# A cross-attention and feed-forward kernel: softmax normalisation chain first in the SyncE slots, opening q and k loads on ScalarE's queue, first loads in halves, transpose pieces later

## The diff under test

In every slot SyncE now issues the steps of the normalisation chain before anything else of that slot, and one to two slots earlier than before (spread in slot 2, store of the reciprocals in 4, reload in 5, results in 11, where 3, 6, 7 and 13 stood). VectorE takes the reciprocals two slots earlier, GpSimd multiplies three slots earlier and ScalarE rounds two slots earlier. T pieces stand behind a third of V; the X piece of the second half goes from slot 20 to 22. In the last opening segment ScalarE's queue issues the q and k loads, and V comes before N. The first context and k weight loads are issued before the start-up semaphore increments, in two halves, and are split in halves. At the end the residual loads come behind the denominators' reload, and `tail_rows` goes to slot 31. The diff, cut (the old `load_k`, `load_q` and first splits, which are moved or replaced, are left out):

```diff
     6: [("K", 0, 3)], 7: [("V", 0, 0, 0), ("whole", 0)],
-    8: [("T", 0)], 9: [("V", 0, 0, 1), ("V", 0, 0, 2)],
+    8: [("V", 0, 0, 1)], 9: [("V", 0, 0, 2), ("T", 0)],
     10: [("F", 0)], 11: [("V", 0, 1, 0), ("V", 0, 1, 1)],
     12: [("X", 0)], 13: [("out", 0), ("load_xr", 1), ("load_x", 1), ("V", 0, 1, 2), ("split", 1)],
     14: [("O", 1, 0)], 15: [("O", 1, 1), ("O", 1, 2)],
     16: [("K", 1, 0)], 17: [("load_raw", 2), ("K", 1, 1), ("quant", 1), ("stats", 1)],
     18: [("K", 1, 2)], 19: [("V", 1, 0, 0), ("apply", 1), ("whole", 1)],
-    20: [("T", 1), ("X", 1)], 21: [("V", 1, 0, 1)],
-    22: [("K", 1, 3)], 23: [("V", 1, 0, 2)],
+    20: [("K", 1, 3)], 21: [("V", 1, 0, 1), ("T", 1)],
+    22: [("X", 1)], 23: [("V", 1, 0, 2)],
 }
...
-    30: [("out", 1), ("tail_rows",), ("V", 1, 1, 1)], 31: [("V", 1, 1, 2), ("split", 2), ("flag",)],
+    30: [("out", 1), ("V", 1, 1, 1)], 31: [("tail_rows",), ("V", 1, 1, 2), ("split", 2), ("flag",)],
...
         10: [("K", 1, 0)], 11: [("K", 1, 1)], 12: [("K", 1, 2)], 13: [("K", 1, 3)],
-        14: [("V", 1, 0)], 15: [("N",), ("bound",), ("V", 1, 1), ("flag",)],
+        14: [("V", 1, 0)], 15: [("V", 1, 1), ("N",), ("bound",), ("flag",)],
...
-                if t < TAIL:
-                    power(t)
-                if t == 1:
+                if t == 0:
 
                     end = Counter(sems, len(SEGMENTS) - 1)
                     normalise(end, 0)
                     normalised_hi(end, 0)
                     normalised_lo(end, 0)
+                if t < TAIL:
+                    power(t)
                 if t >= 2:
                     add(t - 2)
...
+        def load_k(eng, j, quarter):
+
+            src = k_parts[j, :, :, quarter * 4 * P:(quarter + 1) * 4 * P]
+            for part in range(2):
+                for twice in range(2):
+                    at = 64 * twice + 32 * part
+                    eng.dma_start(k_stack[at:at + DH, quarter, :, :].bitcast(F32),
+                                 src[part].rearrange("(h d) t -> d h t", d=DH)).then_inc(sems[f"k_loaded{quarter}"], 16)
+
+        def load_q(eng, j, qb):
+
+            src = q_parts[j, :, :, qb * QB:(qb + 1) * QB]
+            for r in range(4):
+                eng.dma_start(q_stack[DH * r:DH * r + DH, qb, :, :].bitcast(F32),
+                             src[r // 2].rearrange("(h d) t -> d h t", d=DH)).then_inc(sems[f"q_loaded{qb}"], 16)
...
+            staging = {w: probs[:, i, :, :] for i, w in enumerate("kvqo")}
+
+            def load_weight(w, src):
+                sp.dma_start(staging[w], src).then_inc(w_loaded[w], 16)
+
+            for n, chunks in enumerate(CHUNKS):
+                sp.dma_start(raw[:, chunks, :], ctxT[0, :, chunks, 0:CTX_HALF]).then_inc(first_raw[n], 16)
+                sp.dma_start(staging["k"][:, chunks, :], wkT[:, chunks, :]).then_inc(first_wk[n], 16)
             for n in names:
                 sp.sem_inc(sems[n], CREDIT)
-            staging = {w: probs[:, i, :, :] for i, w in enumerate("kvqo")}
-
-            def load_weight(w, src):
-                sp.dma_start(staging[w], src).then_inc(w_loaded[w], 16)
-
-            sp.dma_start(raw[:, :, :], ctxT[0, :, :, 0:CTX_HALF]).then_inc(sems["raw_loaded0"], 16)
-            load_weight("k", wkT)
+            sp.sem_inc(sems["raw_loaded0"], 16)
...
                 j = b * G + c
                 seen_hi = stage = seen_v = 0
                 for slot in range(STEPS):
+                    for first, k, on in ((0, 0, seg.prev), (KT, 1, seg.b)):
+                        if not on:
+                            continue
+                        if slot == first + 2:
+                            ct.wait_alone(sp, "denoms_copied", k)
+                            sp.dma_start(den_c[:, :], denoms[0:P:DH, :]).then_inc(sems["denoms_spread"], 16)
+                        if slot == first + 4:
+                            ct.wait_alone(sp, "recips_ready", k)
+                            sp.dma_start(recip_row.rearrange("h (a j) -> (h a) j", j=G * QB // P), recip_c[:, :]).then_inc(sems["recips_stored"], 16)
+                        if slot == first + 5:
+                            ct.wait_alone(sp, "recips_stored", 16 * k)
+                            sp.dma_start(denoms[:, :], recip_row[:, None, :].broadcast_to((G, DH, QB))) \
+                                .then_inc(sems["recips_loaded"], 16)
+                        if slot == first + 11:
+                            ct.wait_alone(sp, "attn_split", k)
+                            jo = j + k - 1
+                            qo = (1 - k) * QB
+                            for part, src in ((0, o_hi.bitcast(F32)), (1, sums[:, :])):
+                                sp.dma_start(o_parts[jo if k == 0 else j, part, :, qo:qo + QB], src).then_inc(sems["o_stored"], 16)
+                    if not seg.b and seg.prev and slot in (5, 6):
+                        load_residuals(sp, ct, slot - 5)
                     for p in seg.at(slot):
...
                     if seg.s == FIRST_B - 1:
-                        if slot == 3:
-                            all_parts_stored(ct)
-                            load_q(0, 0)
-                        if slot in (5, 7, 9):
-                            load_k(0, (slot - 5) // 2)
...
-                    for first, k, on in ((0, 0, seg.prev), (KT, 1, seg.b)):
-                        if not on:
-                            continue
-                        if slot == first + 3:
-                            ct.wait_alone(sp, "denoms_copied", k)
-                            sp.dma_start(den_c[:, :], denoms[0:P:DH, :]).then_inc(sems["denoms_spread"], 16)
-                        if slot == first + 6:
-                            ct.wait_alone(sp, "recips_ready", k)
-                            sp.dma_start(recip_row.rearrange("h (a j) -> (h a) j", j=G * QB // P), recip_c[:, :]).then_inc(sems["recips_stored"], 16)
-                        if slot == first + 7:
-                            ct.wait_alone(sp, "recips_stored", 16 * k)
-                            sp.dma_start(denoms[:, :], recip_row[:, None, :].broadcast_to((G, DH, QB))) \
-                                .then_inc(sems["recips_loaded"], 16)
-                        if slot == first + (13 if seg.b else 11):
-                            ct.wait_alone(sp, "attn_split", k)
-                            jo = j + k - 1
-                            qo = (1 - k) * QB
-                            for part, src in ((0, o_hi.bitcast(F32)), (1, sums[:, :])):
-                                sp.dma_start(o_parts[jo if k == 0 else j, part, :, qo:qo + QB], src).then_inc(sems["o_stored"], 16)
...
-                if s == len(SEGMENTS) - 1:
-                    load_residuals(sp, ct, 0)
-                    load_residuals(sp, ct, 1)
...
+                    if by_chunk and n in (0, len(todo) // 2):
+                        pe.wait_ge(first_ctx_split, 2 * n // len(todo) + 1)
+                        pe.wait_ge(first_wk_split, 2 * n // len(todo) + 1)
...
+            for n, chunks in enumerate(CHUNKS):
+                act.wait_ge(first_raw[n], 16)
+                nc.scalar.copy(ctx_hi[:, chunks, :], raw[:, chunks, :]).then_inc(first_ctx_hi, 1)
+                act.wait_ge(first_wk[n], 16)
+                nc.scalar.copy(w_hi["k"][:, chunks, :], probs[:, 0, chunks, :]).then_inc(first_wk_hi, 1)
+            act.sem_inc(w_hi_done, 1)
+            act.sem_inc(sems["ctx_hi_done"], 1)
...
+                        if seg.s == FIRST_B - 1 and even in (4, 6, 8, 10):
+                            if even == 4:
+                                for n in range(4):
+                                    for part in ("hi", "lo"):
+                                        ct.wait(act, f"{part}_stored{n}", 0)
+                                load_q(act, 0, 0)
+                            else:
+                                load_k(act, 0, even // 2 - 3)
...
-                        if on and seg.b and even == first + 10:
+                        if on and seg.b and even == first + 8:
                             ct.wait(act, "attn_normed", k)
                             nc.scalar.copy(o_hi, sums[:, :]).then_inc(sems["attn_hi"], 1)
...
+            for n, chunks in enumerate(CHUNKS):
+                dve.wait_ge(first_ctx_hi, n + 1)
+                nc.vector.tensor_tensor(ctx_lo[:, chunks, :], raw[:, chunks, :], ctx_hi[:, chunks, :].bitcast(F32), ALU.subtract).then_inc(first_ctx_split, 1)
+                dve.wait_ge(first_wk_hi, n + 1)
+                nc.vector.tensor_tensor(w_lo["k"][:, chunks, :], probs[:, 0, chunks, :], w_hi["k"][:, chunks, :].bitcast(F32), ALU.subtract) \
+                    .then_inc(first_wk_split, 1)
+            dve.wait_ge(first_ctx_split, 2)
+            dve.sem_inc(sems["ctx_split"], 1)
+            dve.wait_ge(first_wk_split, 2)
+            dve.sem_inc(w_done, 1)
...
                     for first, k, on in ((0, 0, seg.prev), (KT, 1, seg.b)):
-                        if on and even == first + 4:
```

(40 more changed lines are left out.)

## The program it belongs to

```python
x = x + attention(layernorm(x), ctx, ctx, mask, W_q, W_k, W_v, W_o)   # 16 heads of 32
x = x + ffn(layernorm(x), rhs)
# x: (4, 1024, 512); ctx: (4, 2048, 512), float32; the mask is all ones, over query rows
# attention: softmax over 2048 keys, scores clipped to [-50, 50], exp, sum, divide; then @ W_o.T
# ffn: rows of lhs and columns of rhs quantised to int8 by their absolute maximum,
#      (int8 @ int8) * lhs_scale * rhs_scale
```

## Baseline

| | us |
|---|---|
| median of 3 runs (lowest, highest) | 1904.02 (1899.14, 1912.62) |
| profiled execution: its time, its span | 1900.09, 1898.2 |
| PE busy | 1762.8 (93%) |
| DVE busy, ACT busy | 1348.2 (71%), 1310.4 (69%) |
| mean granted TensorE clock | 0.981 of full speed |
| first matmul starts at | 15.90 |
| PE busy in 0 to 16 / 125 to 150 / 1835 to 1898 | 0.10 / 15.48 / 39.00 |
| PE busy in 1140 to 1156 / 1156 to 1176 / 1212 to 1252 | 16.00 / 16.57 / 39.88 |
| granted clock in 1156 to 1176 / 1176 to 1212 / 1212 to 1252 | 0.99 / 0.96 / 1.00 |

### Profiler output for the unedited kernel

The page is one execution under the profiler, slowest core; times in us unless marked ns, Lnnn a source line. Parts: engine busy times, 40 slices in busy tenths (PEclk is TensorE's granted clock), DMA queues, the critical chain, the costliest instruction groups (busy, mean ns, idle before and its releaser), DMA issues.

```text
span 1898.2 us, 30520 instructions
## 1 busy us (share of the span) xinstructions
PE 1762.8 (93%) x10845; PEld 1007.4 (53%) x10872; DVE 1348.2 (71%) x1552; ACT 1310.4 (69%) x1713; POOL 322.4 (17%) x169
## 2 busy tenths in 40 slices
PE   6988999999999998999999999999999999999986
PEld 5985555546455565655555565555655333333333
DVE  4546777766777777778776777877777767676855
ACT  4446777767776776767677676777767777777742
POOL 0000010100112121222103122211311212121213
PEclk9999999999999999999999999999999999999997
DMA  6685555555465555646556564565646454636232
GB/s 236 203 218 155 133 144 132 159 127 150 124 157 148 142 166 135 182 117 178 143 141 171 129 189 117 147 167 137 185 114 166 111 138 97 151 89 150 56 118 100
DMA packets 224543, 276.31 MB, mean 146 GB/s; under 512 B 27136, under 2 KB 141824, under 8 KB 223744
## 3 DMA queue, kind: packets, MB, share of 16 engines
q1 hardware_dynamic: 224384, 274.28, 54.2%
HBM read 181.41 MB, written 92.54 MB: 144 GB/s over the span
## 4 chain that ended last, share of the span: by engine, by line
PE 51%; issue 14%; DVE 11%; DMA 11%; POOL 6%; ACT 5%; SPq 2%; POOLq 0%; ACTq 0%; DVEq 0%
PE tile L788 17%; PE scores L810 14%; PE wsum L826 13%; DMA denoms<-recip_row 8%; DVE acc L1260 7%; ACT probs L996 3%; POOL rstd L1322 3%; PE scores L788 2%; POOL sums L1301 2%; PE tile L853 2%; PE tile L847 1%; SPq L753 1%; DMA recip_row<-recip_c 1%; DMA v_parts<-v_stage 1%; POOL normed L1335 1%
## 5 line engine op out<-in xcount | busy, mean ns | idle before, releaser
L996 ACT ACTIVATE probs<-scores 128x1024 f32<-128x1024 f32 x1024 | 991.8, 1023 | 265.9 <-PE scores L810 263.6
L1260 DVE TENSOR_TENSOR acc<-acc,probs 128x2048 f32<-128x2048 f32 x376 | 892.0, 2372 | 172.1 <-ACT probs L996 158.5
L810 PE MATMUL scores<-q_stack,k_stack 128*128 128x512 f32 x2048 | 616.3, 419 | 55.1 <-ACT probs L996 54.3
L810 PEld LDWEIGHTS scores<-q_stack,k_stack 128*128 128x128 f32 x2048 | 348.4, 189 | 420.9 <-ACT probs L996 272.7
L826 PE MATMUL wsum<-probs,v_sb 128*32 128x512 f32 x4096 | 515.8, 611 | 0.0
L1322 POOL TENSOR_TENSOR rstd<-var_eps,minus_half 128x1 f32<-128x1 f32 x56 | 93.6, 1672 | 863.2 <-DVE var_eps L1159 863.2
L826 PEld LDWEIGHTS wsum<-probs,v_sb 128*32 128x32 f32 x4096 | 104.8, 110 | 243.5 <-issue 221.1
L1211 DVE TENSOR_TENSOR squares<-squares 128x128 bf16<-128x128 bf16 x160 | 39.7, 248 | 156.2 <-ACT squares L1036 155.9
L1301 POOL TENSOR_TENSOR sums<-sums,denoms 128x512 f32<-128x512 f32 x32 | 76.4, 2389 | 401.8 <-DMA denoms<-recip_row 401.8
L1260 DVE TENSOR_TENSOR acc<-probs 128x2048 f32<-128x2048 f32 x32 | 73.4, 2293 | 82.8 <-ACT probs L996 82.8
L788 PE MATMUL tile<-ctx_hi,wk_hi 128*128 128x256 f32 x412 | 115.6, 281 | 1.8 <-DVE ctx_lo L1169 1.8
(11 more groups left out here) (192 smaller groups left out, 1890.4 us busy)
## 6 DMA issues: line engine op xcount, KB each, us to landing
k_stack<-k_parts SPq DMA_DIRECT2D x256, 256.0 KB, 5.8
q_stack<-q_parts SPq DMA_DIRECT2D x128, 256.0 KB, 6.6
v_parts<-v_stage SPq DMA_DIRECT2D x64, 256.0 KB, 4.7
v_sb<-v_parts SPq DMA_DIRECT2D x64, 256.0 KB, 4.6
raw<-ctxT SPq DMA_DIRECT2D x28, 512.0 KB, 4.2
k_parts<-stage_hi SPq DMA_DIRECT2D x96, 128.0 KB, 2.0
k_parts<-stage_lo SPq DMA_DIRECT2D x96, 128.0 KB, 2.0
k_parts<-q_stack SPq DMA_DIRECT2D x64, 128.0 KB, 4.2
```

Of the source, the lines that this page charges most:

```text
L810: last = nc.tensor.matmul(scores[:, h, :], k_stack[:, kt // 4, h, (kt % 4) * P:(kt % 4 + 1) * P], q_stack[:, qb, h, :], start=True, stop=True)
L996: nc.scalar.activation(probs[:, slot % RING, 2 * pair:2 * pair + 2, :], scores[:, 2 * pair:2 * pair + 2, :], ACT.Exp, scale=1.0 / math.sqr ...
L1260: nc.vector.tensor_tensor(acc[:, :, :], other, probs[:, slot % RING, :, :], ALU.add).then_inc(sems["add_done"], 1)
```

## On the chip

Change in run time: -2.9%.

| | before | after |
|---|---|---|
| median of the runs side by side (lowest, highest), us | 1901.58 (1897.16, 1912.62) | 1849.31 (1842.70, 1854.94) |
| span of the profiled execution, us | 1898.2 | 1853.1 |

The ratio is 0.9706, with a 95% interval of 0.9673 to 0.9739: the kernel is 2.9% faster, 52 us. 82 us were forecast. TensorE is busy for 1755.1 us, 95% of the span.

What follows compares the result with a forecast made beforehand. TensorE was taken to bound the kernel. Terms 45 + 15 + 18 + 4 + 3 + 4 = 89 us, taken as 82 for new small waits, gave 1822 us, range 1798 to 1850.

Steps and rivals of the forecast that it cites:

- That TensorE bounds and stands once a segment: Whole kernel: TensorE busy 93% of the span; waits for late exponentials total 54.3 us, about one in each of 16 segments.
- 45 us of waiting and 15 of clock from the chain: Score matmuls, each segment: the earlier normalisation chain removes most of the stall, 45 us of waiting and 15 of clock.
- That the reload no longer stands behind other transfers, and that the chain gains some 9 us while ScalarE asks only 6 us earlier: Denominators' reload, 10.36 us before: freed of other transfers; chain gains some 9 us, ScalarE asks some 6 us earlier.
- The moved pieces, 18 us: Moved X and T pieces: give back most of TensorE's waits of 15.6 and 6.5 us, say 18.
- The opening, 4 + 3 us: Kernel start some 4 us earlier; of 9.5 us lost in the last opening segment perhaps 3 come back.
- The end, 4 us: Kernel end: the spread takes 9.79 us behind large loads, and perhaps 4 come back.
- The way to the slower side: Reload still 10 us, ScalarE asking 6 us sooner: stall grows 2 us per 32 halves, about 1945 us; slower chance 0.02.

## Looking back

### Why the prediction was right in its direction and 30 us off in its size

**The main cause.** The kernel became 52 us faster because the normalisation chain of each segment's first half now finishes before ScalarE asks for its product; the exponentials, and TensorE behind them, no longer stand there. With the whole chain put back the kernel took 1880.9 us, with only the second half's chain put back 1825.7: the first half's early chain is worth 55 us. The same chain in the second half cost 24 us of it (ratio 0.9706 for the change, 0.9580 with the second half's chain as before). The moved T and X pieces gave 14 us, with the old table the ratio being 0.9778. 82 us were forecast, and the time of 1849.3 us lies only just inside the range's upper end of 1850.

**That TensorE bounds and stands once a segment: right, but not always in the same half.** A middle segment's first half fell from 58.00 to 52.29 us with TensorE busy for all of it. In three of the last four segments the stall before was in the second half: TensorE stood 3.0 us there for the exponentials.

**45 us of waiting and 15 of clock from the chain: 60 forecast, 31 measured.** The 60 were meant for the whole chain. The first half's alone gave 55, and both halves' together 31. In a middle segment's first half, from one copy of the denominators to the next, 3.4 of the 5.7 us gained were idle time, and 2.3 were busy time, at a granted clock of 1.00 instead of 0.97 (a mix of 1.2 and 2.4 GHz).

**That the reload no longer stands behind other transfers, and that the chain gains some 9 us while ScalarE asks only 6 us earlier: true of the first half, false of the second.** This is the step that failed: one half was read and its balance was taken for both, and the second half entered the sum as no loss. In the first half the reciprocal moved from 20.4 to 10.9 us behind the copy of the denominators, and the reload took 5.9 us instead of 10.4. In the second half of a last segment the reciprocal moved from 13.0 to 8.1 us, but the reload then stood behind four k loads and took 12.9 us. The product was done 2.6 us sooner, ScalarE asked 4.4 us sooner, and TensorE's wait grew from 3.0 to 4.8 us. With the rounding, the subtraction and the store two slots later in the second half and the transfers left early, the three second halves of the last segments took 122.9 us instead of 139.5, with the reload as slow as before (12.2 us), and the whole kernel 1816.6 us. So it was the early asking that cost there, not the slow reload alone.

**A second path that was not in the sum: what stands in SyncE's queue.** In the middle segments the second half cost more by another way. The two result stores of slot 27, two slots earlier than before, were issued ahead of a store of q. That store went out 3.31 us after the start of its rounding and landed 7.73 us later, and ScalarE waited for its stage buffer, 24.8 us in all. With only these result stores two slots later it went out after 1.95 us and landed in 6.6, the middle second halves fell from 437.6 to 423.1 us and the kernel to 1832.3 us, while TensorE's waits of up to 5.1 us in the last segments stayed. SyncE did not wait for GpSimd's subtraction in these halves, as had been expected: the stores themselves were in the way. The Trainium skill's page "DMA: Bandwidth & Descriptors", section "Queues, rings and completion order", says that on each DMA engine the descriptors of one queue are consumed in ring order. The runs agree: the same 256 KB reload took 5.8 us with the raw and k loads behind it and 12.2 us with them ahead.

**A third, which no run tried alone: GpSimd's early product beside VectorE.** In the first halves of the last four segments the product now starts 0.06 us ahead of a VectorE instruction that normalises 128 rows of 512, and that instruction takes 1.50 us instead of 0.55. The four halves took 194.3 us; in the kernel with the old table of pieces, where the product starts 0.3 to 0.5 us after it, they took 185.9. When only the result stores were moved, one of these halves had the next such VectorE instruction at 1.12 us instead of 0.49, beside the product, and took 48.7 us instead of 46.6.

**The moved pieces, 18 us: right in kind, mis-sized.** The waits of 15.6 and 6.5 us are gone, but putting the pieces back cost 14 us.

**The opening, 4 + 3 us: about right in its sum, by luck in its parts.** The first matmul starts at 8.55 us instead of 15.90, 7.4 us earlier for 4 forecast. In the last opening segment nothing came back of the 9.5 us: between 130 and 150 us TensorE waits 8.9 us for `v_stage` and 2.3 us for `kmax`, 1.7 us more. The first copy of denominators comes 5.7 us earlier. This was read from the two traces and not tried alone, so the shares of the split loads, of V ahead of N and of the burst on ScalarE's queue stay open. The twelve k loads on ScalarE's queue took a median of 8.3 us to land, against 6.9 for the same twelve on SyncE's before; the four q loads took 5.3 us against 6.2. The same page of the Trainium skill, section "Issuing engines are not separate DMA queues", says that the queues of different issuing engines share the DMA engines, so that a second issuer adds none of its own; the slower k loads agree with it, the q loads do not decide.

**The end, 4 us: wrong.** From the last copy of denominators to the end took 68.6 us before and 70.1 after. The spread of the denominators landed in 6.2 instead of 9.8 us, but the residual loads, now issued behind the reload, became the wait. VectorE's first residual in the change:

```profile
1801.02 0.75 DVE L545 SCALAR_TENSOR_TENSOR probs<-scores,mask_f,probs 128x512 f32<-128x512 f32 x1 [10.37 <-DMA probs<-x]
```

It stood 10.37 us for a load that was there in time before. That it makes up the whole loss was not tried.

**The way to the slower side,** a reload still slow with ScalarE asking sooner in every half, is what happened in the second halves of the last segments, and only there and at a smaller price. Its time does not follow from its terms: 2 us in each of 32 halves are 64, and less the other gains of 29 us the time is about 1939 us, not 1945.

### What to carry to other kernels

When a dependent chain is moved ahead, move the producers and transfers, and leave the in-order engine's wait where it was until the trace shows slack. With the second half's chain wholly at its old place the kernel took 1825.7 us, with transfers, product and rounding early 1849.3, and with transfers and product early and the rounding, the subtraction and the result stores at their old slots 1816.6. Balance each place where the chain runs by itself, since the same slots hold other loads. On an in-order queue ask of each transfer what stands behind it: two result stores, two slots earlier than they had to be, delayed a store of q whose buffer held the critical engine, and moving them back alone gave 18 us. And look at what another engine does beside an instruction that is moved: VectorE's took 1.50 us instead of 0.55 beside GpSimd's.

### What the runs showed that was not expected

The landing time of one 256 KB reload hung on its neighbours in the queue, from 5.4 and 5.8 us to 12.2 and 12.9 us, more than the two slots that were at stake. Standing first in the slot was not the same as landing first: in the second halves of the last segments, where the chain was issued first, the wait for the reciprocal held the k loads back until they were in the reload's way, and with the same slots but the chain's transfers behind the loads of each slot these three halves took 16 us less (123.3 against 139.5), while the first seven halves took 14 us more. And a wait of 2 to 5 us cost more than itself: behind the wait of 4.80 us, four score matmuls took 2.14 us instead of 1.2, with a granted clock of 0.93 over that half and 0.96 before the change.
